# Setup of a decoder layer: key and query weights loaded in halves, the first two normalisations moved up, the matrix engine given transposes of the identity

**Trace summary.** One profiled execution on the slowest core, in us unless ns is written; L12 is line 12 of the kernel. 1 busy time (PEld: TensorE's weight loads), 2 busy tenths in 40 slices (PEclk: granted clock), 3 DMA queues, 4 the chain that ended last, 5 costly groups with the idle time before them and its releaser, 6 DMA issues.

```text
span 749.2 us, 17240 instructions
## 1 busy us (share of the span) xinstructions
PE 699.1 (93%) x5337; PEld 637.5 (85%) x5337; DVE 463.5 (62%) x1117; ACT 451.3 (60%) x1579; POOL 394.5 (53%) x400
## 2 busy tenths in 40 slices
PE   6798999899987998999997899999999999999998
PEld 6687888788767888999887799899989999989997
DVE  3756777577764786999955455455545554544654
ACT  3436888577886876777743555555555555545462
POOL 7213666476665538777746937987078000005640
PEclk9999999899999999999999999999999999999999
DMA  9337545354506980000431343564243111113430
GB/s 286 100 94 234 138 129 143 85 142 128 143 15 230 383 307 35 28 24 26 149 106 50 131 150 134 192 213 151 97 127 129 40 42 35 43 35 92 128 100 28
DMA packets 95040, 90.68 MB, mean 121 GB/s; under 512 B 32523, under 2 KB 86181, under 8 KB 94981
## 3 DMA queue, kind: packets, MB, share of 16 engines
q1 hardware_dynamic: 84741, 60.56, 26.4%
q0 software_dynamic: 8640, 29.23, 11.7%
q10 hardware_dynamic: 1600, 0.15, 0.2%
HBM read 53.35 MB, written 36.57 MB: 120 GB/s over the span
## 4 chain that ended last, share of the span: by engine, by line
PE 66%; DVE 12%; issue 6%; SPq 5%; POOL 5%; DMA 3%; ACT 3%; DVEq 0%; POOLq 0%; ACTq 0%
PE PQ L276 12%; PE PQ L277 12%; PE PQ L278 12%; SPq L419 4%; PE PQ L899 4%; PE PQ L1163 4%; PE PQ L840 3%; PE PQ L887 2%; PE PQ L1098 2%; PE PQ L1100 2%; PE PQ L1099 2%; PE PQ L915 2%; PE PQ L820 2%; POOL prob L560 2%; PE PQ L880 1%
## 5 line engine op out<-in xcount | busy, mean ns | idle before, releaser
L276 PE MATMUL PQ<-wts,hth 128*128 128x256 f32 x424 | 124.5, 294 | 1.9 <-DVE htl L1474 1.9
L277 PE MATMUL PQ<-wts,hth 128*128 128x256 f32 x424 | 120.1, 283 | 0.0
L278 PE MATMUL PQ<-wts,htl 128*128 128x256 f32 x424 | 119.3, 281 | 0.0
L1474 DVE TENSOR_TENSOR htl<-PQ,hth 128x512 fp32r<-128x512 f32 x106 | 69.1, 687 | 51.1 <-ACT hth L1206 50.8
L560 POOL TENSOR_TENSOR prob<-prob,rden 128x512 f32<-128x512 f32 x64 | 67.1, 1048 | 54.1 <-DVE rden L1604 52.1
L1371 ACT ACTIVATE prob<-PQ,negm 128x77 f32<-128x77 f32 x240 | 74.5, 365 | 34.5 <-DVE negm L1772 34.5
L1285 ACT ACTIVATE prob<-PQ,negm 128x128 f32<-128x128 f32 x256 | 90.6, 385 | 4.1 <-DVE negm L1598 2.0
L1206 ACT ACTIVATE hth<-PQ 128x512 fp32r<-128x512 f32 x106 | 58.6, 598 | 50.2 <-PE PQ L1163 50.1
L1444 ACT ACT_TABLE_LOAD x37 | 47.5, 1283 | 62.0 <-DVE PQ L1933 62.0
L276 PEld LDWEIGHTS PQ<-wts,hth 128*128 128x128 f32 x424 | 80.4, 190 | 2.4 <-issue 1.9
L277 PEld LDWEIGHTS PQ<-wts,hth 128*128 128x128 f32 x424 | 81.0, 191 | 0.0
(11 more groups left out here) (241 smaller groups left out, 2121.9 us busy)
## 6 DMA issues: line engine op xcount, KB each, us to landing
slots<-zeros SPq DMA_DIRECT2D x16, 1024.0 KB, 9.9
raw<-in_L_ffn_exp_w_dram POOLq DMA_DIRECT2D x16, 1024.0 KB, 5.8
Q<-turned_q SPq DMA_DIRECT2D x96, 64.0 KB, 2.3
K<-turned_k SPq DMA_DIRECT2D x48, 128.0 KB, 2.5
xf_sb<-slots SPq DMA_DIRECT2D x39, 128.0 KB, 2.0
slots<-y_sb SPq DMA_DIRECT2D x37, 128.0 KB, 1.7
turned_q<-flat_q SPq DMA_DIRECT2D x32, 128.0 KB, 2.4
turned_k<-flat_k SPq DMA_DIRECT2D x8, 512.0 KB, 3.1
```

Of the source, the lines that this page charges most:

```text
L276: pe.matmul(o, lh, rh, start=start, stop=False)
L277: pe.matmul(o, lh, rl, start=False, stop=False)
L278: return pe.matmul(o, ll, rh, start=False, stop=stop)
L1474: return dve.tensor_tensor(o, whole, high.bitcast(F32), ALU.subtract)
```

**Timings so far.**

- runs of the kernel: 755.13 us median of 3 (753.06 to 755.81)
- the profiled execution: 751.12 us, of which the span from first to last instruction 749.2
- PE busy: 699.1 us, 93% of the span
- DVE, ACT, POOL busy: 62%, 60%, 53%
- mean granted clock of PE: 0.982 of full speed

**Task.**

```
x = x + self_attention(layernorm(x), Wq, Wk, Wv, Wo, last_k_init, last_v_init)
x = x + cross_attention(layernorm(x), ctx_768, w_q, w_k, w_v, w_out, b_out)
x = x + shared_and_top2_of_8_experts(layernorm(x))
```

**Modification.** Five edits, all in the setup:

1. SP loads `xk` and `xq` in two column halves each (512 of 1024 columns, a semaphore each), and PE waits for the half that its chunk needs.
2. `warmed(n)`: PE turns the identity into a part of PQ3 that nothing reads; 6 times between `ident` and ctx, 8 times between CH_CT and CH_K.
3. DVE: `moments(0)`, `variance(0)` move from behind `queries_low(5)` to behind `queries_low(0)`; `normalized_self(0)`, `moments(1)`, `variance(1)` from behind the first `WTl` to behind `queries_low(2)`; `normalized_self(1)` from ahead of CH_V's copies to behind `queries_low(5)`.
4. POOL clears `Q` once CH_A is done (`CH_A + 8`) instead of CH_V.
5. The wait for `xv` moves into `contexts`.

```diff
+    WARM = (6, 8)
-        sp.dma_start(xk_sb[:, :, :], xk.rearrange("(c p) n -> p c n", p=CH)).then_inc(ld["xk"], 16)
-        sp.dma_start(xq_sb[:, :, :], xq.rearrange("(c p) n -> p c n", p=P)).then_inc(ld["xq"], 16)
+        for n in range(2):
+            cols = slice(n * XA // 2, (n + 1) * XA // 2)
+            sp.dma_start(xk_sb[:, :, cols], xk.rearrange("(c p) n -> p c n", p=CH)[:, :, cols]).then_inc(ld_xk[n], 16)
...
             if t == 1:
                 pool.wait_ge(a["ln"], C + 8)
-                pool.wait_ge(p_pe, CH_VW)
+                pool.wait_ge(p_pe, CH_A + 8)
...
+        def warmed(n):
+            for k in range(n):
+                pe.transpose(PQ[3][:, 1, 0:P], ident[:, :], ident[:, :])
+
         pe.wait_ge(ident_made, 2)
+        warmed(WARM[0])
         pe.wait_ge(ld["ctx"], 16)
...
         last.then_inc(p_pe, 1)
+        warmed(WARM[1])
...
-        def contexts(first, w_sb):
+        def contexts(first, w_sb, landed):
             for ch in range(2):
+                pe.wait_ge(landed[ch], 16)
                 ps = begins(first + ch)
...
         for n in range(8):
             queries_low(n)
-            if n == 5:
+            if n == 0:
                 dve.wait_ge(ld["x"], 16)
                 moments(0)
                 variance(0)
+            if n == 2:
+                normalized_self(0)
+                moments(1)
+                variance(1)
+            if n == 5:
+                normalized_self(1)
...
-            if ch == 0:
-                normalized_self(0)
-                moments(1)
-                variance(1)
...
-        normalized_self(1)
```

More of the change, by code:

```diff
@@ L284, in pass_waits @@
         eng.sem_inc(passed, 1)
-    ld = {n: sem("ld_" + n) for n in ("x", "x2", "w4", "ctx", "last", "lastv", "xq", "xk", "xv", "xo",
+    ld_xk, ld_xq = [sem(f"ld_xk{n}") for n in range(2)], [sem(f"ld_xq{n}") for n in range(2)]
+    ld = {n: sem("ld_" + n) for n in ("x", "x2", "w4", "ctx", "last", "lastv", "xv", "xo",
                                       "small", "biases")}
@@ L351, in _ @@
         sp.dma_start(ctx_sb[:, :, :], ctx.rearrange("b k d -> k b d")).then_inc(ld["ctx"], 16)
-        sp.dma_start(xk_sb[:, :, :], xk.rearrange("(c p) n -> p c n", p=CH)).then_inc(ld["xk"], 16)
-        sp.dma_start(xq_sb[:, :, :], xq.rearrange("(c p) n -> p c n", p=P)).then_inc(ld["xq"], 16)
+        for n in range(2):
+            cols = slice(n * XA // 2, (n + 1) * XA // 2)
+            sp.dma_start(xk_sb[:, :, cols], xk.rearrange("(c p) n -> p c n", p=CH)[:, :, cols]).then_inc(ld_xk[n], 16)
+        for n in range(2):
+            cols = slice(n * XA // 2, (n + 1) * XA // 2)
+            sp.dma_start(xq_sb[:, :, cols], xq.rearrange("(c p) n -> p c n", p=P)[:, :, cols]).then_inc(ld_xq[n], 16)
         sp.dma_start(X[:, 0:2, :], xf[:, 0:2, :]).then_inc(ld["x"], 16)
@@ L764, in contexts @@
                 last.then_inc(p_pe, 1)
-        pe.wait_ge(ld["xk"], 16)
         pe.wait_ge(p_act, CH_CT + 1)
         pe.wait_ge(p_dve, CH_CT + 1)
-        contexts(CH_K, xk_sb)
-        pe.wait_ge(ld["xq"], 16)
+        contexts(CH_K, xk_sb, ld_xk)
         for ch in range(2):
+            pe.wait_ge(ld_xq[ch], 16)
             ps = begins(CH_WQ + ch)
@@ L803, in _ @@
         last.then_inc(p_pe, 1)
-        pe.wait_ge(ld["xv"], 16)
-        contexts(CH_V, xv_sb)
+        contexts(CH_V, xv_sb, [ld["xv"]] * 2)
         pe.wait_ge(ld["xo"], 16)
```

**After the run.** Run time went down by 0.71%.

The changed kernel takes 749.54 us in the median of 17 runs (745.04 to 757.61), the one before 755.33 in 17 runs beside it (751.25 to 759.35). The ratio is 0.9929, interval 0.9907 to 0.9951: by it 5.4 us faster, between 3.7 and 7.0 (the medians differ by 5.8). The ratio leaves out one execution of the changed kernel, at 757.61, that fell in a slower state of the chip. The forecast was 7.7 us, 747.4.

A forecast was written before the change was run, and what follows sets the result against it. PE, busy 93% of the span, was taken as the bound, idle or slow in the setup. Terms 4.1 + 2.8 + 0.8 = 7.7 gave 743.4 profiled, 747.4 as median; own range 744.5 to 749.5, with rivals 743.5 to 752.

The forecast's parts named there:

- rival 1: Setup, CH_K: turns don't raise the clock, which rises at 8.6 to 11.5; gain 6.0, time 749.1; chance 0.20.
- Turns and halves, 4.1: Setup, PE: earlier key weights and clock rise start the contracted queries at 11.9 to 13.0 instead of 16.45; gain 4.1 us.
- is never late: Setup, key weights: the second half of xk lands at 6.8 us, so CH_K never waits for it.
- Rival 2: Setup, key weights: first half lands no sooner, CH_K starts at 6.84 but fast; gain 6.7, time 748.4; chance 0.07.
- DVE's order, 2.8: Setup, DVE: moving normalisations and statistics removes 3.1 us ahead of the copies PE waits for; the term is 2.8 us.
- unchanged: Setup, ACT: its 1.89 us issue of a bias transfer, ahead of its work on WTh, stays as it was.
- The charge of 0.2 to 0.3: Setup, DVE: 0.2 to 0.3 us deducted for work moved among the eight low halves, which have 2.2 us of slack.
- POOL's clearing beginning "at the moment": Setup: clearing of Q starts as DVE reaches tile 1's normalisation; if first, about 0.4 us lost, term 2.4.
- Clock after the wait, 0.8: Setup, PE behind 37.13: a shorter hole may keep the clock up; bounds 0 and 1.7 us, half taken, 0.8.
- Nothing fixed in time behind the setup: After the setup: later loads are issued on semaphores of the same chain, so the shift should reach the end.
- rival 3: Mostly self-attention: two to three more slow clock stretches take back 3.4 to 5.1 us; 751 to 752.5; chance 0.15.
- Rival 4: Setup: half clock through the contracted queries makes the kernel 4.4 us slower, 759.5; chance 0.05.

The follow-up runs named there:

- after_again: The changed kernel, unchanged, profiled a second time: first query product at 33.50 us; timed again at 754.41 us, ratio 0.9952 to the kernel before.
- after_third: The changed kernel, unchanged, profiled a third time: first query product at 33.62 us; timed 749.66 us, ratio 0.9909 to the kernel before.
- after: The changed kernel in its first profile: span 750.8 us, first query product at 33.83 us; timed 749.54 us, ratio 0.9929 to the kernel before.
- first pair: The first profiles of the kernel before and the changed kernel: spans 749.2 and 750.8 us, first query product at 41.96 and 33.83.
- blocked: The kernel before, with DVE waiting for POOL's first clearing of Q before it normalises tile 1: first query product at 44.72 us; no timing given.
- no_turns: The changed kernel without the identity turns (both counts 0): first query product at 37.83 us; timed 755.55 us, ratio 0.9956 to the kernel before.
- whole_loads: The changed kernel with xk and xq loaded whole as before, turns kept: first query product at 38.36 us; no timing given.
- more_turns: The changed kernel with 12 turns instead of 8 ahead of CH_K and 12 more behind CH_V: timed 753.11 us, ratio 0.9968 to the kernel before.
- third pair: The third profiles of the kernel before and the changed kernel, both unchanged: spans 754.3 and 747.4 us.

**Why the prediction was right, and where it wasn't.**

The direction and the range (743.5 to 752) held. The gain was put at 7.7 and is 5.4 (3.7 to 7.0) by the first timing, 3.6 and 6.9 by the ratios of the two others (0.9952, 0.9909). The three terms describe one profile of the kernel before that proved an outlier, and in the pair profiled first they come out close in sum, 4.55 + 3.74 - 0.16 = 8.1 against 7.7, with errors of 0.5, 0.9 and -1.0 that nearly cancel: that is luck. Against the two other profiles of before, the means are 3.1 + 0.8 - 0.6 = 3.3. How often an execution of the kernel before runs into the collision isn't shown, so how the timed 5.4 is made up of gains of 3.3 and 8.1 stays open. That 749.54 lies nearer to rival 1's 749.1 than to the forecast's 747.4 is chance: the traces contradict rival 1. The short end of that profile did no harm, since the forecast was set against the median of the runs.

*Turns and halves, 4.1.* The start of the contracted queries moved from a mean of 16.1 (three profiles) to 12.8: 3.3, and 4.55 in the pair profiled first. The turns bring the rise of the clock forward: the last slow record of CH_K starts at 7.7 or earlier in all seven profiles with turns and halves, and at 11.0 or later in the six without turns. In four of the seven PE had done nothing but transposes when CH_K's first weight load ran fast. Rival 1, with its rise at 8.6 to 11.5, falls. With it falls, for this kernel, the sentence of the Trainium skill, "TensorE: Matmul & The Clock Gate", Part 4: here transposes of float32 do bring full clock. What was off is the sentence that the second half at 6.8 "is never late": the first half was used at 6.58 instead of 5.4 in after_again, the second at 8.86 in after_third. I took one run's landing for the landing. Rival 2 nearly holds in one of the eight profiles with halves, with CH_K at 6.58.

*DVE's order, 2.8.* This is the term whose size failed. From the contracted queries to inputs_turned, before takes 20.68, 17.56 and 17.87, after 16.9 to 17.0: the term is 3.7 in the first pair and 0.6 to 0.9 otherwise. I read the 2.01 us of the normalisation as the order's standing price. It was a collision in one profile of three. The 3.7 adds up as 1.6 of collision (2.01 against 0.40), 1.4 of the bias transfer's late issue (1.89 against 0.45) and 0.7 of the order itself; I had written of that issue that it was "unchanged" and had counted it nowhere. The changed kernel takes such lateness up: its first profile had an issue of 1.35 and still took 16.94, since DVE's copies wait for PE there in the other profiles. The 1.18 us for the first normalisation and the statistics, with the 0.3 of the second, was counted in full, but DVE's copies now wait 0.73 us for the second CH_V chunk, so only 0.6 to 0.7 reaches PE. The charge of 0.2 to 0.3 for the crowded low halves was for nothing: from the contracted queries to CH_V's first chunk PE takes 10.89 us before and after. POOL's clearing beginning "at the moment" of the normalisation was right: in all eight profiles with the new order it starts 0.02 to 0.04 us behind the normalisation's end, a narrow escape each time.

*Clock after the wait, 0.8.* inputs_turned to the first query product takes 3.3 when the clock stays up and 4.8 to 5.0 when it falls (6.06 in blocked). It fell in one profile of three of before and in one of three of after, so the term is nearer 0, and -0.2 in the first pair. The size 1.5 to 1.7 was right. So was the belief that a shorter hole makes the fall rarer, over all the profiles: it fell behind all four holes of 3 us and more, behind three of the nine of 1.55 to 2.51 (after with 1.58, no_turns with 1.64, whole_loads with 1.55), and not behind the 0.23 of more_turns. What was wrong is that the hole before is usually 4.9: it was 2.19 and 2.51 in the two other profiles, in the same group as the 1.6 after.

*Nothing fixed in time behind the setup.* Right: in the first pair the lead stayed between 7.5 and 8.3 us over 620 us, in the second between 3.2 and 3.8 up to the last gathers. My own test for rival 3, "over 714 from there", counted from inputs_turned, gave 722 and would have said that the clock had taken the gain back. It was the holes, which I had not listed among the things that vary. Self-attention can differ by a few us of clock from profile to profile, as rival 3 has it, but in the third pair that was in favour of the changed kernel.

*Rival 4* asked for the clock to stay down into the contracted queries; no profile has it.

**What to carry to other kernels.**

A stall that you subtract has to be one that occurs in every run. If it hangs on which of two engines comes first, or on how long a transfer takes to issue or to land, take more than one profile of the kernel before, or price it by the share of runs in which it occurs. And before you explain a difference between two profiled spans, line the two up instruction by instruction: here the change had its gain at 34 us and kept it until 669, and what hid it was a disturbance that both kernels have. Turns that are to bring PE's clock up want their work ready behind them: in the one profile in which PE stood for 1.06 us between the turns and CH_K and the clock was not yet up, they bought nothing.

**What the runs showed of the hardware that was not expected.**

- Transposes alone, 14 or 18 of the identity and 4 of ctx, raised PE's clock in four of seven profiles: all 32 weight loads behind them at 186 to 247 ns, median 189, against medians of 310 to 337 in the six profiles without turns. In the three others the clock was up only after 4 to 9 of the weight loads.
- A float32 normalisation from SBUF to SBUF on DVE and a memset on POOL exclude each other: 0.40 us alone, 1.26, 1.85 and 2.01 beside a clearing; eight copies out of PSUM by DVE take 2.63 beside one and 2.62 alone.
- In the last 68 us of the program PE is idle for 7.6 to 11.6 us, with single holes of up to 3.2, in eleven of twelve profiles in which POOL issues 32 indirect gathers, and for 3.7 us when SP issues 32 plain transfers of the same size. Whole kernel: 740.5 us in two single runs, against medians of 749.5 to 754.4 for the changed one.
- The issue of one transfer of 4 KB in pieces of 4 bytes took ACT 0.45 us in eight profiles and up to 1.89 in the others.
